# Loops written out, and the B, C and dt columns of a Mamba input projection regrouped

### Which function is being tuned?

```
x = x + mamba(haar_gate(x, cond))        # W_in: 256 -> z 512, x 512, B 64, C 64, dt 8
x = x + moe(recurrence_A(x, cond))       # gated recurrence over 512 tokens; 1 shared + 7 routed experts
x = x + wkv(recurrence_B(x, cond))       # second recurrence over 512 tokens; log-space WKV
x = x + tree_ffn(modulated(x, cond))

# mamba
proj = x @ W_in.T;  z, xc, B, C, dt = split(proj)
xc = silu(causal_conv4(xc));  dt = clip(softplus(dt + dt_bias), 1e-4, 0.5)
y = ssd_chunked(xc, -exp(A_log), B, C, dt);  y = rmsnorm(y) * silu(z);  return y @ W_out.T

# recurrence A, one token t
fused = sigmoid([x_t, h] @ w_W + w_b);  m = x_t @ wx_W + wx_b + fused[:256] * (h @ wh_W + wh_b)
h = fused[256:] * h + (1 - fused[256:]) * tanh(m)

# recurrence B, one token t
f, o, g = split(x_t @ Wk + h @ Wr)
c = c * sigmoid(f) + (1 - sigmoid(f)) * tanh(g);  h = sigmoid(o) * tanh(c)
```

### What does the change do?

All hardware loops become Python loops, so that every iteration is emitted as instructions of its own and all semaphore values and offsets become constants. The columns of Mamba's input weights are stored as z, x, C, B, dt instead of z, x, B, C, dt. B and dt then come from one product of 72 columns where there were two, of 64 and 8. The turned C and B come from one product of 128 output rows into bank 4 where there were two of 64 rows into banks 4 and 5.

```diff
-OFF_X, OFF_B, OFF_C, OFF_DT = DI, 2 * DI, 2 * DI + NS, 2 * DI + 2 * NS
+OFF_X, OFF_C, OFF_B, OFF_DT = DI, 2 * DI, 2 * DI + NS, 2 * DI + 2 * NS
...
-            with pool.Fori(1, NSLOT) as i:
+            for i in range(1, NSLOT):
                 slot(i)
...
-            with pe.Fori(1, B + 1) as it:
+            for it in range(1, B + 1):
...
                 for c in range(UN):
                     for k in range(KD):
                         tk = uT[:, k, c * P:(c + 1) * P]
-                        mm_(bdt[:, c, 0:NS], tk, win[:, k, OFF_B:OFF_B + NS], start=k == 0, stop=k == KD - 1)
-                    for k in range(KD):
-                        tk = uT[:, k, c * P:(c + 1) * P]
-                        last = mm_(bdt[:, c, NS:], tk, win[:, k, OFF_DT:], start=k == 0, stop=k == KD - 1)
+                        last = mm_(bdt[:, c], tk, win[:, k, OFF_B:], start=k == 0, stop=k == KD - 1)
                 last.then_inc(p_bdt, 1)
-                for bank, off in ((4, OFF_B), (5, OFF_C)):
-                    for k in range(KD):
-                        last = mm_(ps[0:NS, bank], win[:, k, off:off + NS], uT[:, k], start=k == 0, stop=k == KD - 1)
+                for k in range(KD):
+                    last = mm_(ps[:, 4], win[:, k, OFF_C:OFF_C + 2 * NS], uT[:, k], start=k == 0, stop=k == KD - 1)
                 last.then_inc(p_bc, 1)
...
-            with pe.Fori(1, NSLOT) as i:
+            for i in range(1, NSLOT):
                 slot(i)
...
-            with act.Fori(1, B + 1) as it:
+            for it in range(1, B + 1):
...
-                nc.scalar.copy(BT, ps[0:NS, 4]).then_inc(a_bc, 1)
-                nc.scalar.mul(CT, ps[0:NS, 5], NS ** -0.5).then_inc(a_bc, 1)
+                nc.scalar.copy(BT, ps[NS:, 4]).then_inc(a_bc, 1)
+                nc.scalar.mul(CT, ps[0:NS, 4], NS ** -0.5).then_inc(a_bc, 1)
...
-            with act.Fori(1, NSLOT) as i:
+            for i in range(1, NSLOT):
                 slot(i)
...
-            with dve.Fori(1, B + 1) as it:
+            for it in range(1, B + 1):
...
-            with dve.Fori(1, NSLOT) as i:
+            for i in range(1, NSLOT):
                 slot(i)
...
+    order = np.r_[0:2 * DI, 2 * DI + NS:2 * DI + 2 * NS, 2 * DI:2 * DI + NS, 2 * DI + 2 * NS:DPROJ]
...
-        "b2": col(f["L0_cond_b2"]), "WinT": turned(f["L0_attn_W_in"]),
+        "b2": col(f["L0_cond_b2"]), "WinT": np.ascontiguousarray(f["L0_attn_W_in"].T[:, order]),
```

### Where does the old version spend its time?

How to read it: one execution, slowest core, us unless ns; L and a number is a source line. 1 busy time by engine, 2 the same in 40 slices (tenths; PEclk the granted TensorE clock), 3 DMA queues, 4 the chain that set the end, 5 groups by cost and what they waited for, 6 DMA issues and landing times.

```text
span 3076.2 us, 128040 instructions
## 1 busy us (share of the span) xinstructions
PE 2831.1 (92%) x48252; PEld 2494.4 (81%) x48252; DVE 1885.5 (61%) x10192; ACT 1130.2 (37%) x5347; POOL 371.1 (12%) x1215
## 2 busy tenths in 40 slices
PE   6899599999999999999999999999999999639999
PEld 4555499999999999999899999999999999624444
DVE  5767638384756566565747383847565665566663
ACT  2333216152534344342525162525343343223331
POOL 3000001010101111111101010101011111042200
PEclk8988695959686777768685959586867777659999
DMA  2000700000000000000000000000000000100000
GB/s 98 0 0 0 227 1 5 3 5 3 4 3 4 4 3 4 3 5 2 5 2 6 3 5 2 5 3 4 4 4 4 3 4 3 61 14 0 7 7 14
DMA packets 26204, 41.26 MB, mean 13 GB/s; under 512 B 8129, under 2 KB 18617, under 8 KB 25273
## 3 DMA queue, kind: packets, MB, share of 16 engines
q1 hardware_dynamic: 25529, 32.42, 3.2%
HBM read 30.32 MB, written 2.10 MB: 11 GB/s over the span
## 4 chain that ended last, share of the span: by engine, by line
PE 86%; DVE 7%; issue 4%; ACT 2%; POOL 1%; DMA 0%; DVEq 0%; SPq 0%; POOLq 0%; ACTq 0%
PE ps L683 35%; PE ps L742 22%; PE ps L754 10%; PE ps L840 4%; PE ps L857 3%; PE ps L653 3%; PE ps L808 2%; PE ps L636 1%; PE ps L527 1%; PE ps L554 1%; DVE arena L1168 1%; PE ps L715 1%; PE ps L609 1%; PE ps L566 1%; DVE arena L1606 1%
## 5 line engine op out<-in xcount | busy, mean ns | idle before, releaser
L683 PE MATMUL ps<-hfB,wB 128*128 128x4 bf16 (+2 forms) x18432 | 601.1, 170 | 61.9 <-DVE hfB L1353 33.6
L683 PE MATMUL ps<-hfA,wA 128*128 128x4 bf16 (+2 forms) x18432 | 590.5, 170 | 65.6 <-DVE hfA L1292 35.4
L683 PEld LDWEIGHTS ps<-hfA,wA 128*128 128x128 bf16 x18432 | 541.6, 104 | 99.3 <-DVE hfA L1292 28.9
L683 PEld LDWEIGHTS ps<-hfB,wB 128*128 128x128 bf16 x18432 | 551.1, 105 | 85.6 <-DVE hfB L1353 27.8
L1413 DVE TENSOR_TENSOR sgM<-sgM,ps 128x256 f32<-128x256 f32 x352 | 148.4, 421 | 591.6 <-ACT sgM L985 591.2
L742 PE MATMUL ps<-hA,arena 128*128 128x128 f32 x3392 | 469.2, 289 | 0.0
L742 PEld LDWEIGHTS ps<-hA,arena 128*128 128x128 f32 x3392 | 439.3, 205 | 0.0
L985 ACT ACTIVATE sgM<-ps 128x256 f32<-128x256 f32 x352 | 135.3, 384 | 794.9 <-PE ps L742 794.9
L754 PE MATMUL ps<-hE,arena 128*128 128x128 f32 x2816 | 372.2, 275 | 0.0
L754 PEld LDWEIGHTS ps<-hE,arena 128*128 128x128 f32 x2816 | 342.7, 192 | 0.0
L1251 DVE TENSOR_REDUCE smB<-ps 128x8 f32<-128x32 f32 x1536 | 288.7, 188 | 50.6 <-PE ps L683 38.4
(11 more groups left out here) (254 smaller groups left out, 3608.6 us busy)
## 6 DMA issues: line engine op xcount, KB each, us to landing
arena<-in_rg SPq DMA_DIRECT2D x7, 640.0 KB, 7.3
arena<-in_ru SPq DMA_DIRECT2D x7, 640.0 KB, 7.6
arena<-in_rd SPq DMA_DIRECT2D x7, 640.0 KB, 8.1
arena<-in_xT SPq DMA_DIRECT2D x2, 1024.0 KB, 7.1
outT<-arena SPq DMA_DIRECT2D x8, 256.0 KB, 2.6
arena<-in_fWinT SPq DMA_DIRECT2D x1, 2040.0 KB
arena<-in_WinT SPq DMA_DIRECT2D x1, 1160.0 KB, 9.6
arena<-in_fWoutT SPq DMA_DIRECT2D x1, 1024.0 KB
```

The source lines that it names most:

```text
L683: last = mm_(y[:, m - lo, q, 0:parts], w3[:, part, k, cols[m] * P:(cols[m] + 1) * P], h3[:, 0:parts, k], start=part == 2 and m == lo and k ...
```

### What were the times without the change?

| what | value |
|---|---|
| median of 3 runs | 3087.88 us (3081.53 to 3089.69) |
| the profiled execution's own time | 3079.18 us |
| its span in the profile | 3076.2 us |
| TensorE products busy | 2831.1 us (92%), 48252 |
| VectorE busy | 1885.5 us (61%) |
| ScalarE busy | 1130.2 us (37%) |
| GpSimd busy | 371.1 us (12%) |
| chain that ended last | PE 86%, DVE 7%, issue 4%, ACT 2%, POOL 1% |
| of it, by line | L683 (steps) 35%, L742 22% and L754 10% (experts) |

### What was predicted before the run?

The prediction took the chain that ends last to run mostly through TensorE, mostly in the fifteen looped slots. From 3088 us it took 58 us for turns and 2 us for Mamba, giving 3028 us, range 3010 to 3050 us.

### What happened to the run time?

New time over old: 0.9875, so faster.

The changed kernel takes 3046.44 us (3043.77 to 3047.0), the kernel before on the same chip 3084.7 us. The ratio is 0.9875, with a 95% interval of 0.9854 to 0.9896, so the gain is about 38 us.

A forecast was written before the change was run, and what follows sets the result against it.

The forecast's parts named there:

- side: Whole kernel: 0.93 chance of faster by over 0.3%, 0.04 within 0.3%, 0.03 slower.
- mechanism of the turn: Loop over slots 1 to 15: each turn stops TensorE twice, 2.25 and 1.90 us; slot 1's head has no stop.
- The turn's price, 58 us: Slot loop's 14 turns: 3.4 us each by idle time, 4.6 us by length, 48 to 64 us, taken as 58 us.
- Inside a step I expect nothing: Recurrent steps within slots: no gain, as the round trip through VectorE and ScalarE, not register work, sets the step.
- Mamba, 2 us gained: Mamba's merged products and loop turn: 0 to 1 us per sequence, 2 us in all, as TensorE would only wait earlier.

### Why was the prediction right, and where a step of it missed?

**The main cause.** The gain of 38 us (3084.7 to 3046.4 us, ratio 0.9875, 0.9854 to 0.9896) comes from the turns of the hardware loop over slots 1 to 15, at which TensorE, ScalarE and VectorE each stop. With the loops written out and Mamba's products as before, the ratio is 0.9871 (0.9846 to 0.9896). In the trace the stop ahead of a slot's first step fell from 2.06 to 0.11 us. The second, of 1.6 to 1.9 us inside the first step in the two slots looked at, is gone, and the first step became 1.51 us shorter (3.83 to 2.32 us). That is 3.46 us for each of 14 turns, 48 us. Longer steps gave part of it back, and in the traces slots 1 to 15 as a whole became 38.2 us shorter.

**Range, side and mechanism of the turn: right.** The forecast was 3028 us, with 3010 to 3050 us as range. It named both stops at a turn and the missing one at the head of slot 1, and that is what went. But it forecast a gain of 60 us, and 38 us came: the price of a turn and the nothing for the steps both erred to the same side, and only the width of the range held them.

**The turn's price, 58 us: about 10 us too high.** The forecast had 3.4 us a turn by TensorE's idle time and 4.6 us by the length of a slot, and went between them. The trace bears out the idle time: 3.46 us. The length took in something else. Slot 2 took 145.5 us from its first step to the next slot's, where the forecast read 146.0 us from a stretch with round bounds, and slot 1, the measure for a slot without a stop, has experts and inputs of 68.11 us against a mean of 68.78 us in slots 2 to 14, a part that goes up and down by 1.5 us from slot to slot with and without the loop.

**"Inside a step I expect nothing": wrong.** The forecast argued that slots 0 and 16, already written out, took 2.24 us a step and the loop's slot 1 2.21 us, so the round trip through VectorE and ScalarE set the step and register work was harmless. The first half was right and the second drew the wrong lesson: the 0.03 us was the price of being written out. On VectorE the operations that give the next h, hfA of recurrence A and hfB of recurrence B, wait on two semaphores: an early one, and a late one that ScalarE raises. In the loop a register operation took the early one; written out, a separate instruction takes the late one, and the operation starts 0.06 us behind it. The median step became 2.242 us (2.213 us before). Without the stop, the steps of a slot became about 0.45 us longer by their mean, and 31 times the median's 0.029 us would be 0.9 us; over fourteen slots that is 6 to 13 us given back. With the two waits in the other order the ratio was 0.9754 (0.9735 to 0.9773) and a slot's steps took 70.9 us instead of 73.2 us, which shows that the order of the waits makes the steps longer. It does more than undo the loss (the loop had 2.213 us a step, this order has 2.186 us), so the forecast also overlooked a gain that lay open in slots 0 and 16.

**The turns of the engines overlap.** The stops were read on TensorE, as if its own jump made both. With only TensorE's loop written out the gain was 22 us (3078.2 to 3056.1 us), and ScalarE then stood 2.4 us behind its own jump with TensorE waiting for it. The Trainium skill's page "Advanced Engine Details and Errata", section "Control Flow Timing", puts a compare-and-branch at about 108 ns. Here the branch records before slot 2 are followed by the engine's next instruction only after 2.6 us on ScalarE (604.09 to 606.72 us) and 2.9 us on VectorE (601.75 to 604.60 us), so the measured turn decides. Mamba's loops, with 59 (ScalarE), 133 (VectorE) and 570 (TensorE) instructions in an iteration, and GpSimd's loop over the slots, with 253, turned in 0.23 to 0.33 us. The dear turns are those of the slots on ScalarE, VectorE and TensorE, with 464, 1,049 and 5,922. In ten slots the kernel before fetched 5.49 MB of instructions and the changed one 4.48 MB, which means that the loop's body came in anew at each turn. With only Mamba's products merged and all loops kept, the second stop stood after 64 products instead of 44, just the 20 products by which the body of Mamba's loop was shorter, so it hangs on the place in the instruction stream. The Trainium skill's page "Advanced Engine Details and Errata", section "ISA Cache", gives an instruction cache of 32 KB, 128 KB on TensorE, in lines of 16 KB or 256 instructions. From that page's figures I estimate 2,048 instructions for TensorE, where a slot's body has about 2,900 products with as many weight loads. The fetches in the trace agree with that. For ScalarE the same estimate is 512 instructions, and its body has 464, too near to tell. No run changes the length of a body alone.

**Mamba, 2 us gained: not seen.** The forecast had the merged products lie under ScalarE's table load. That fits: TensorE's work between 20 and 325 us fell from 265 to 255 us and no time came of it. At a mean granted clock of 0.88 Mamba ended at 321.9 us with the merged products and at 321.4 and 320.9 us without them. In the profiled pair it ended 6.2 us later, with a clock of 0.85 against 0.88. The clock moved between kernels whose Mamba code is the same: with only the order of the waits in the slots changed, it was 0.88. I did not forecast the clock in Mamba at all. Whether the merged products make the lower level likelier stays open. With the loops kept, the merged products did give 5 us (ratio 0.9982, 0.9973 to 0.9992), but in the trace Mamba ended later there, at 324.5 us, and the gain lies in the second stop of the slots' turns, which became shorter at its new place.

**The sum.** For a turn the forecast had 4.1 us; the traces show 1.95 + 1.06 - 0.11 = 2.9 us a slot, where the 1.06 us is what the shorter first step left after the longer other steps, and the 0.11 us is what experts and inputs took more. Of the 38.2 us of slots 1 to 15, 31.7 us are left in the spans of the profiled pair, as Mamba took 6.2 us.

### What carries over to other kernels?

Price a hardware loop by all its engines, and read the idle time after the jump on each one, since the turns overlap: TensorE's alone gave 22 us (ratio 0.9929) and all together 38 us (0.9875). Look first at loops with a long body; Mamba's loops, with 59 to 570 instructions, turned in about 0.3 us here, and there was little to win by writing those out. When a loop is written out, look at every operation on the critical round trip that waits on two semaphores: name the one that comes last first, so that the operation itself waits for it and the other is taken early. Here this lowered the ratio from 0.9875 to 0.9754; in the traces, slots and steps hold 38.9 us of the 47.7 us between the two. If two such round trips share the engines, shorten both: one alone moved the ratio only to 0.9850 (hfA, whose interval overlaps that of the change) or to 0.9833 (hfB, whose interval just clears it).

### What did the runs show that I had not expected?

- The order of two waits in the source decides which of them gets an instruction of its own, and that is worth 0.06 to 0.07 us each time the late one does (the start of hfB 0.102 against 0.032 us after the end of the ScalarE operation before it).
- Two coupled recurrences gained 2.2 us of steps a slot from shortening both and 0.1 to 0.3 us from shortening either.
- A jump back in a long body (464 and 1,049 instructions) keeps ScalarE and VectorE 2.4 to 3.0 us from their next instruction, and TensorE idle for about 2 us; in a short one (59 and 133 instructions on the same engines, 253 on GpSimd, 570 on TensorE) it takes 0.23 to 0.33 us.
- The second stop of TensorE's turn moved by 20 products when 20 products were taken out of the code ahead of the loop. That kernel was 5 us faster.
- The same Mamba code ended between 321.9 and 327.5 us in four kernels, as the mean granted clock there was 0.88 or 0.85.
